# Attention on TensorE: where the second half of a head's value products and the last two transposes stand

**Profiler page.** One profiled execution on the slowest core, in us unless ns is written; L12 is line 12 of the kernel. 1 busy time (PEld: TensorE's weight loads), 2 busy tenths in 40 slices (PEclk: granted clock), 3 DMA queues, 4 the chain that ended last, 5 costly groups with the idle time before them and its releaser, 6 DMA issues.

```text
span 3686.4 us, 62199 instructions
## 1 busy us (share of the span) xinstructions
PE 3597.9 (98%) x21300; PEld 2972.5 (81%) x21300; DVE 2655.5 (72%) x6298; ACT 2539.4 (69%) x5277; POOL 2241.1 (61%) x2312
## 2 busy tenths in 40 slices
PE   7999999999999999999999999999999998999998
PEld 6888888888888888887888888888888886788887
DVE  7888888888888888866555555555555554888886
ACT  6888989888889888864444444444444443888887
POOL 7777788778778787733333433334334333877874
PEclk9999999999999999999999999999999998999999
DMA  2112110010000100111000000000000001111111
GB/s 67 58 57 64 65 55 22 27 35 27 28 28 27 35 25 23 38 64 39 28 21 21 21 21 21 21 21 21 21 20 21 21 12 53 44 55 47 61 55 35
DMA packets 144175, 131.43 MB, mean 36 GB/s; under 512 B 6416, under 2 KB 142736, under 8 KB 143888
## 3 DMA queue, kind: packets, MB, share of 16 engines
q1 hardware_dynamic: 143888, 127.56, 10.8%
HBM read 93.99 MB, written 33.55 MB: 35 GB/s over the span
## 4 chain that ended last, share of the span: by engine, by line
PE 78%; ACT 10%; DVE 9%; issue 2%; POOL 1%; DMA 0%; POOLq 0%; DVEq 0%; ACTq 0%
PE L_front_ps L1708 13%; PE L_hp_ps L1779 9%; PE L_scores_ps L1708 9%; PE L_oT_ps L1008 9%; PE L_pT_ps L991 9%; PE L_scores_ps L971 7%; PE L_scores_ps L908 6%; ACT L_probs L670 6%; PE L_scores_ps L937 5%; PE L_ha_ps L1795 5%; PE L_scores_ps L921 4%; ACT L_pT L685 3%; DVE L_pT L809 2%; DVE L_probs L787 1%; DVE L_stats L405 1%
## 5 line engine op out<-in xcount | busy, mean ns | idle before, releaser
L566 POOL TENSOR_SCALAR L_probs<-L_probs,L_row_recip 128x512 f32<-128x512 f32 x1024 | 700.1, 700 | 271.0 <-DVE L_row_recip L796 266.7
L1473 POOL TENSOR_TENSOR L_a<-L_a_full,L_a 128x512 fp32r<-128x512 f32 x256 | 338.6, 1323 | 800.4 <-ACT L_a_full L1523 800.3
L670 ACT ACTIVATE L_probs<-L_probs,L_row_shift 128x512 f32<-128x512 f32 x1024 | 736.7, 720 | 111.8 <-DVE L_row_shift L787 108.9
L809 DVE TENSOR_TENSOR L_pT<-L_pT_ps,L_pT 128x512 fp32r<-128x512 f32 x1024 | 678.4, 683 | 66.2 <-ACT L_pT L685 55.3
L685 ACT ACTIVATE L_pT<-L_pT_ps 128x512 fp32r<-128x512 f32 x1024 | 582.2, 599 | 131.9 <-PE L_pT_ps L991 125.8
L787 DVE CUSTOM_DVE_ANT_0 L_probs<-L_scores_ps,L_mask 128x512 f32<-128x512 f32 x1024 | 651.0, 685 | 22.4 <-PE L_scores_ps L971 22.4
L1521 ACT ACTIVATE L_a<-L_a_full 128x512 fp32r<-128x512 f32 x256 | 161.9, 632 | 689.3 <-DVE L_a_full L1653 689.1
L1008 PE MATMUL L_oT_ps<-L_pT,L_v_sb 128*128 128x512 f32 x2048 | 602.9, 416 | 5.0 <-ACT L_oT_part L655 5.0
L991 PE MATMUL L_pT_ps<-ident,L_probs 128*128 128x128 f32 x4096 | 546.8, 276 | 9.0 <-POOL L_probs L566 6.9
L991 PEld LDWEIGHTS L_pT_ps<-ident,L_probs 128*128 128x128 f32 x4096 | 452.5, 141 | 107.7 <-issue 72.4
L971 PE MATMUL L_scores_ps<-L_kT,L_qT 64*128 64x512 f32 x3072 | 430.0, 409 | 9.7 <-DVE L_normed_x L755 5.8
(11 more groups left out here) (150 smaller groups left out, 5986.4 us busy)
## 6 DMA issues: line engine op xcount, KB each, us to landing
L_x_sb<-x SPq DMA_DIRECT2D x64, 512.0 KB, 4.0
res<-x SPq DMA_DIRECT2D x64, 512.0 KB, 3.8
x<-res SPq DMA_DIRECT2D x48, 512.0 KB, 3.5
L_adj_sb<-adj SPq DMA_DIRECT2D x48, 256.0 KB, 2.9
out<-res SPq DMA_DIRECT2D x16, 512.0 KB, 3.9
L_adj_sb<-adj_t SPq DMA_DIRECT2D x16, 256.0 KB, 4.2
L_first_stage<-L_qkv SPq DMA_DIRECT2D x2, 768.0 KB, 7.1
L_later_stage<-L_qkv SPq DMA_DIRECT2D x8, 192.0 KB, 2.5
```

The source lines that it names most:

```text
L566: nc.gpsimd.tensor_scalar(part, part, row_recip[:, h % 4, q:q + 1], 1.0, ALU.mult, ALU.mult,).then_inc(probs_ready, 1)
L670: nc.scalar.activation(part, part, ACT.Exp, bias=row_shift[:, h % 4, q:q + 1], scale=-1.0, accum_out=row_sum[:, h % 4, q:q + 1],).then_inc ...
L809: nc.vector.tensor_tensor(pT[LO][:, i % RING], pT_ps[:, i % BANKS], exact(pT[HI][:, i % RING]), ALU.subtract).then_inc(pT_lo, 1)
L1473: nc.gpsimd.tensor_tensor(a_sb[LO][:, t], a_full[:, t], exact(a_sb[HI][:, t]), ALU.subtract).then_inc(tanh_lo, 1)
```

**Timings so far.**

| what | before |
|---|---|
| median of three runs | 3692.54 us (3689.93 to 3694.33) |
| the profiled execution's own time | 3688.29 us |
| span of its profile | 3686.4 us |
| TensorE matmul busy | 3597.9 us, 98% |
| VectorE busy | 2655.5 us, 72% |
| ScalarE busy | 2539.4 us, 69% |
| GpSimd busy | 2241.1 us, 61% |
| granted TensorE clock, mean | 0.994 |
| chain that ended last | PE 78%, ACT 10%, DVE 9%, issue 2%, POOL 1% |

**Task.**

```python
q, k, v = split_heads(h @ Wq), split_heads(h @ Wk), split_heads(h @ Wv)
sim = einsum('bhid,bhjd->bhij', q, k) * DIM_HEAD ** (-0.5)
sim = where(adj[:, None], sim, -finfo.max)
attn = softmax(sim, axis=-1)
out = einsum('bhij,bhjd->bhid', attn, v)
return merge_heads(out) @ Wo + bo
```

**Change tried.** In each slot all four value tiles of head `h - 1` (eight matmuls) are issued behind the first two transposes of head `h`, ahead of the chunks. The last two transposes of head `h` are then the last work of the slot, and the next slot's scores follow them. The other engines' orders stay.

```diff
                 transpose(h, 1)
                 times_values(h - 1, 0)
                 times_values(h - 1, 1)
+                times_values(h - 1, 2)
+                times_values(h - 1, 3)
                 chunk("k", 0)
                 chunk("q", 1)
                 chunk("v", 0)
                 chunk("x0", 1)
                 chunk("x1", 1)
                 transpose(h, 2)
                 transpose(h, 3)
-                times_values(h - 1, 2)
-                times_values(h - 1, 3)
```

**Forecast.** The prediction took TensorE to bound the attention layers; losses of 35, 38 and 10 us made 83 us, against some 20 us won, giving 3752 us, 8 times in 10 between 3700 and 3800 us.

**After the run.** The kernel now needs 1.8% more time.

The changed kernel took 3760.15 us (median of four runs, 3758.32 to 3762.93) against 3692.82 us: a ratio of 1.0184, 95% interval 1.0166 to 1.0202. It is 67 us slower; the spans of the two profiles differ by 69.9 us.

What follows compares the result with a forecast made beforehand.

Steps and rivals of the forecast that it cites:

- The late q chunk: 8-head odd slots without an x chunk: q chunk ends 1.10 us later, scores wait for its read, a loss of 0.6 us.
- The output copies as a further 0.5 us behind it: Same slots: ScalarE's copies end near 906.3, value products could start at 905.75; 0.5 us more, 1.1 us per slot, 35 us.
- The h slots: 48 odd slots with an h chunk: two more ScalarE reads behind a late q read delay scores, about 0.8 us each, 38 us.
- Even slots seem to have just enough room.: Even slots, which make k and v chunks: seem to have just enough room, no loss entered in the sum.
- y slots lose 0.2 us each: The 48 odd slots with a y chunk: about 0.2 us lost each, 10 us.
- 20 us won by fewer changes between kinds of work: Every slot: one change from transposes to value products saved, 0.05 to 0.1 us, 13 to 25 us over 256 heads.
- The other side of the forecast: Attention stretches: idle ScalarE absorbs delays, saved changes remain, ending near 3675 us; faster by over 0.2% given 0.12.

**Why the prediction was right in size and wrong in parts.**

Terms first. A slot is TensorE's work for one head; layer 1 has 8 heads, layers 0 and 3 have 4. Even slots make the k and v chunks, odd slots the q chunk. The q chunk, and in some odd slots two x chunks (an h slot makes the transposed input of a batch to come, a y slot the output projection of the batch before), share PSUM banks with the scores, and ScalarE and then VectorE must read such a bank before the next slot's scores may use it. "The new order" is the change: the last two value tiles ahead of the chunks, the last two transposes at the slot's end.

The measured cause: the change loses 67 us, most of it because TensorE waits ahead of the scores for the q or h chunk to be read; the slots with these waits account for 60 of the 69.9 us between the two profiles. Its waits for the read of q grew from 2.8 to 25.0 us and those for the reads of h from 6.4 to 36.1 us. The chunks end 0.95 us later in their slots, and between chunk and scores four value matmuls are gone. The two transposes that are left cover 0.97 us, where before the two groups covered 1.90 us; the reads of a q chunk are through only 1.67 us behind its end. With the new order only in the odd slots without an x chunk the kernel lost 29 us, and only in those with an h chunk 36 us: 65 of the 67 us.

- **The late q chunk.** The prediction had the scores wait 0.6 us in each 8-head odd slot without an x chunk. The trace shows a wait of 0.63 us in such a slot, and with the new order in those slots alone they took 7.44 us instead of 6.73. The mechanism was right; the loss is 0.72 us. Two sizes inside it were off and partly cancelled: the chunk came 0.95 us later and not 1.10, and the reads took 1.67 us from the chunk's end, where the forecast allowed 1.4.
- **The output copies as a further 0.5 us behind it.** Wrong. The copies ended 2.41 us behind the slot's first scores and the value products started 2.47 us behind them, without a wait. I had added up ScalarE's full durations, but neighbouring instructions overlap: the q read of 0.60 us started 0.50 us ahead of the next instruction, the two pT copies took 1.07 us together. The Trainium skill, page "ScalarE: Activation LUTs", section "What ACT_TABLE_LOAD costs", has neighbouring ACTIVATEs overlap by about 93 ns; the 0.10 us here agrees. From the start of the q read to the end of the output copies it was 3.85 us before and 3.88 after. The slot lost 0.72 us, not 1.1, and the group 22 us, not 35.
- **The h slots.** Predicted 0.8 us each in 48 slots, 38 us. Measured 0.83, 0.69 and 0.89 us in the three layers, 44 slots, 35 us, all in the second half of the scores; with the new order in h slots alone the kernel lost 36 us. Right in size and in place. One premise was not: the q read there, of which the prediction says that it "already starts late", began 5.10 us behind the slot's first scores in layer 0, about as in the 8-head slots without an x chunk (5.08). What makes the wait is the chain q read, exponential, two h reads on ScalarE and VectorE's reads behind them.
- **"Even slots seem to have just enough room."** True for their own length (8.18 and 8.19 us behind a y slot), and wrong as a judgement of their part. With the new order in even slots alone the kernel lost 43.5 us, and its even slots behind a y slot took 8.17 us; the loss showed in the unchanged odd slots and in the scores behind them. The k chunk and the last transposes come later there, and ScalarE stands idle for 0.8 to 0.9 us. Its copies of the transposes come late, VectorE's masks of the next slot begin 1.67 us behind the scores instead of 1.00, and ScalarE is late at the next q read. With nothing but the last transposes of even slots moved behind the value products the kernel lost 31 us. In the full change this part is hidden: a read starts at the later of chunk and ScalarE, and with its own chunk late a slot takes 7.44 us, with both late 7.45. So the parts measure 43.5 + 29 + 36 = 109 us and the whole 67, and a sum that left the even slots out still came out.
- **y slots lose 0.2 us each.** Wrong in sign: they became 0.05 to 0.13 us shorter, 4 us in all. Why the y products ran faster isn't known; no run was made for it.
- **20 us won by fewer changes between kinds of work.** Wrong, it is nothing. The eight value matmuls in one run take 1.95 us against 1.02 + 1.10 in two runs, 0.17 less, but the transposes ahead of the scores take 0.97 us where they took 0.79 ahead of value products, 0.18 more.
- **Not in the sum:** 7 us at the ends of the attention stages, where nothing is left to fill the waits, and some 9 us in small amounts before the first scores and in the other slots.

The forecast's sum is 83 - 20 = 63 us lost and the measured loss 67 us, but the terms missed to both sides: 13 us too much for the copies, 3 for the h slots, 20 us too much gain, 14 us for the y slots with the wrong sign, 16 us left out. That 3752 came near 3760 is in good part luck.

The other side of the forecast had ScalarE's idle time, a tenth or more of these stretches, absorb the delays because they don't add up over slots. They indeed don't add up (109 us against 67), but the longer of two delays remains. And the idle time was smaller: in three slots of the kernel before ScalarE was busy for 6.14 of 6.72, 7.14 of 7.60 and 8.01 of 8.16 us, idle for 2% to 9%. When the full change was run with ScalarE reading the h chunks ahead of an exponential, 0.6 to 0.7 us earlier (VectorE's reciprocal moved along), the kernel gained 7 us and not the expected 25 to 32: the output copies still ended 3.2 us behind the first scores (layer 0) and now held up the value products.

**What to carry to other kernels.**

Work of an engine that looks free to move may be the cover under which other engines read its last result: before moving it, measure from the end of each producer to its next reader-dependent instruction, and compare with the reading chain (here 1.67 us against 0.97 us of cover). Price a move in the slots behind it too: an engine at 90% and more of its slot, as ScalarE was here, can carry a pause over the border, directly or through an engine that works behind it. And undo the parts one at a time before adding their costs: here two delays on one wait counted as the longer and not as the sum (43.5 + 29 + 36 us alone, 67 together).

**What the runs showed that I had not expected.**

- A group's pace on TensorE depends on what follows it. Four value matmuls take 1.02 us from their start to the next group's when a q chunk follows, 1.10 when scores follow; the eight-matmul transposes take 0.79 us ahead of value products and 0.97 ahead of scores. So pulling like groups together saved 0.17 us at one place and lost it at the other.
- ScalarE is 69% busy over the span and yet has almost no room in single slots: in the kernel before, in the even slot from 386.20 to 394.36 (8.16 us, behind an h slot), it was busy for 8.01 us and VectorE for 7.97. The idle time of the average lies elsewhere, in odd slots with a y chunk and in the graph layer (its digit on the profile's page falls from 8 or 9 to 4 there). A pause of 0.8 us just ahead of a full stretch has little to be made up in.
